# Second attention's preamble: row totals taken from the raw rows on TensorE, and the first step's projections and keys moved in among the statistics

## The edit

The normalising pass over the chunks is gone. TensorE now multiplies the raw rows by a matrix `spread` that holds rstd/512 of each row in the column of its item, and the shifts (minus mean times rstd), summed per item, are added afterwards. Item 0's rows are loaded after chunk 1 and normalised, transposed and projected between the chunks; K of item 0 is split, written and stacked before the gates, V of item 0 is copied out before them, and only Q of item 0 (its evacuation needs the gates) is split, written and stacked after them. The rows of item 1 are loaded behind the last chunk and normalised on ScalarE ahead of the Sqrt of chunk 4. The steps begin with step 1.

```diff
@@ SyncE
             for c in range(CHUNKS):
                 if c >= XC:
                     sp.wait_ge(mean_used, c - XC + 1)
                 sp.dma_start(xc[:, c % XC, :, :], x_v[:, c * CH:(c + 1) * CH, :]).then_inc(loaded[c % XC], 16)
-            rows_in(0)
+                if c == 1:
+                    rows_in(0)
+            rows_in(1)
             sp.wait_ge(bsplit, 1)
...
-            sp.wait_ge(free_ok, 1)
+            def parts_of(q):
+                for i in range(3):
+                    sp.dma_start(parts[0, i, 2 * q:2 * q + 2].rearrange("j p n -> p j n"), qp[:, i, 2 * q:2 * q + 2, :]).then_inc(parts_out, 16)
+
+            sp.wait_ge(keys_out, 1)
+            parts_of(1)
+            sp.wait_ge(mean_used, CHUNKS)
+            sp.wait_ge(parts_out, 48)
+            for g in range(2):
+                stack(0, g, 1)
...
+            sp.wait_ge(q_parts, 1)
+            parts_of(0)
+            sp.wait_ge(parts_out, 96)
+            for g in range(2):
+                stack(0, g, 0)
+            sp.wait_ge(free_ok, 1)
+            rows_in(2)
             steps(step)
@@ GpSimd
+            def splits(lo, hi, done):
...
+            pool.wait_ge(keys_hi, 1)
+            splits(2, 4, keys_out)
+            pool.wait_ge(qk_hi, 1)
+            splits(0, 2, q_parts)
@@ ScalarE
-            for c in range(CHUNKS):
+            def deviation(c):
                 act.wait_ge(varok, c + 1)
                 nc.scalar.activation(rstd[:, c * CH:(c + 1) * CH], tmp[:, 0, c * CH:(c + 1) * CH], ACT.Sqrt).then_inc(sdok, 1)
+            deviation(0)
+            deviation(1)
...
+            normalise(0)
+            deviation(2)
+            act.wait_ge(xt_ps, 1)
+            nc.scalar.copy(xT[:, :, :], p_t[:, 0:2, :]).then_inc(xt_ok, 1)
+            deviation(3)
+            normalise(1)
+            deviation(4)
+            deviation(5)
+            act.wait_ge(qk_ev, 2)
+            nc.scalar.copy(flat(qp[:, 0, 2:4, :]), flat(qf[:, 2:4, :])).then_inc(keys_hi, 1)
+            deviation(6)
+            deviation(7)
@@ VectorE
             stats(0)
             for c in range(CHUNKS):
                 if c + 1 < CHUNKS:
                     stats(c + 1)
-                dve.wait_ge(sdok, c + 1)
-                of = rstd[:, c * CH:(c + 1) * CH]
-                ch.then(V.reciprocal(of, of))
-                for t in range(CH):
-                    at = c * CH + t
-                    V.tensor_scalar(xc[:, c % XC, t, :], xc[:, c % XC, t, :], mean[:, at:at + 1], rstd[:, at:at + 1], ALU.subtract, ALU.mult).then_inc(normed, 1)
...
+                if c == 4:
+                    dve.wait_ge(g_in, 112)
+                    evacuate(2)
+                    evacuate(3)
+                rescale(c)
+                if c == 5:
+                    for i in range(BT):
+                        dve.wait_ge(v_ps, i + 1)
+                        V.tensor_copy(vw[:, i, :], p_p[:, i % 2, 0:D]).then_inc(v_ev, 1)
...
+            evacuate(0)
+            evacuate(1)
+            V.tensor_copy(flat(ng[:, :, :]), p_s[:, 2, 256:256 + BATCH * HEADS]).then_inc(free_ok, 1)
@@ new on VectorE
+            def rescale(c):
+                dve.wait_ge(sdok, c + 1)
+                of = slice(c * CH, (c + 1) * CH)
+                ch.then(V.reciprocal(rstd[:, of], rstd[:, of]))
+                V.scalar_tensor_tensor(mean[:, of], mean[:, of], -1.0, rstd[:, of], ALU.mult, ALU.mult).then_inc(shifts, 1)
+                for b in range(c * CH // BT, (c + 1) * CH // BT):
+                    V.tensor_scalar(spread[:, BT * b:BT * b + BT, b], rstd[:, BT * b:BT * b + BT], 1.0 / SEQ, None, ALU.mult).then_inc(normed, 1)
@@ TensorE
-            for b in range(BATCH):
-                pe.wait_ge(normed, BT * (b + 1))
-                for i in range(BT):
-                    last = mm(p_p[0:BATCH, 1, 0:D], sel[:, 15 - b:31 - b], xc[:, b // 2 % XC, BT * (b % 2) + i, :], start=b + i == 0, stop=b == BATCH - 1 and i == BT - 1)
-                if b % 2:
-                    last.then_inc(mean_used, 1)
+            def totals(c):
+                pe.wait_ge(normed, CH // BT * (c + 1))
+                for n in range(c * CH, (c + 1) * CH):
+                    last = mm(p_t[0:BATCH, 2, 0:D], spread[:, n, :], xc[:, c % XC, n % CH, :], start=n == 0, stop=n == TILES - 1)
+                last.then_inc(mean_used, 1)
+
+            pe.wait_ge(wt_ok, 7)
+            pe.wait_ge(staged, BT)
...
+            totals(0)
+            totals(1)
+            pe.wait_ge(xt_ok, 1)
...
+            totals(2)
+            totals(3)
+            for i in range(BT):
+                if i >= 2:
+                    pe.wait_ge(v_ev, i - 1)
...
+                if i == 1:
+                    totals(4)
+                    totals(5)
+            totals(6)
+            totals(7)
```

More of the change, by code:

```diff
@@ L1588, in stage_b @@
         take = lambda lo, n, parts_=P: pool_[0:parts_, lo:lo + n]
-        sel = take(0, 31)
+        shs = take(0, 8, BATCH)
         hb = take(32, 4)
@@ L1602, in stage_b @@
         gch = take(920, D, BATCH)
+        spread = take(1400, TILES * BATCH).rearrange("p (t b) -> p t b", b=BATCH)
+        msum = take(1400 + TILES * BATCH, BATCH)
         gdiag = take(1180, BATCH * HEADS, BATCH).rearrange("p (b h) -> p b h", b=BATCH)
@@ L1612, in stage_b @@
                  "suf_ps suf_ev ct_ps ct_ok ctx_ok o_ps o_ev s_ps smax t_ps exp_ev pv_ps m_ok mt_ps mt_ok "
-                 "m_in parts_out xr_in x_out w_ready w_exp ones_in mean_used xb_in back_ps back_ev sw_ok vg_ok ot_ok heads_on out_seen vs_ok shifts dch pch").split()
+                 "m_in parts_out xr_in x_out w_ready w_exp ones_in mean_used xb_in back_ps back_ev sw_ok vg_ok ot_ok heads_on out_seen vs_ok shifts keys_hi keys_out msum_ok dch pch").split()
         S_ = {n: sem(n) for n in names}
@@ L1617, in stage_b @@
          suf_ps, suf_ev, ct_ps, ct_ok, ctx_ok, o_ps, o_ev, s_ps, smax, t_ps, exp_ev, pv_ps, m_ok, mt_ps, mt_ok,
-         m_in, parts_out, xr_in, x_out, w_ready, w_exp, ones_in, mean_used, xb_in, back_ps, back_ev, sw_ok, vg_ok, ot_ok, heads_on, out_seen, vs_ok, shifts, dch, pch) = [S_[n] for n in names]
+         m_in, parts_out, xr_in, x_out, w_ready, w_exp, ones_in, mean_used, xb_in, back_ps, back_ev, sw_ok, vg_ok, ot_ok, heads_on, out_seen, vs_ok, shifts, keys_hi, keys_out, msum_ok, dch, pch) = [S_[n] for n in names]
         stacked = [[sem(f"stacked{par}_{g}") for g in range(2)] for par in range(2)]
@@ L1629, in steps @@
         def steps(step):
-            step(0, 0, proj=True, s=False, t=False, fin=False)
             step(1, 1, proj=True, s=True, t=False, fin=False)
@@ L1642, in _, with rows_in, stack @@
         def _(sp):
+            def rows_in(k):
+                wait(sp, staged, BT * k)
+                sp.dma_start(xb[:, :, :], x_v[:, BT * k:BT * k + BT, :]).then_inc(xb_in, 16)
+            def stack(par, g, q):
+                to, order = ((qs, SPLIT_Q), (ks, SPLIT_K))[q]
+                for i, part in enumerate(order):
+                    sp.dma_start(to[i * HD:(i + 1) * HD, par, g * SH:(g + 1) * SH, :],
+                                 r_view[par, part, q, :, g * SH:(g + 1) * SH, :]).then_inc(stacked[par][g], 16)
             for c in range(CHUNKS):
@@ L1646, in _ @@
                 sp.dma_start(xc[:, c % XC, :, :], x_v[:, c * CH:(c + 1) * CH, :]).then_inc(loaded[c % XC], 16)
-            def rows_in(k):
-                wait(sp, staged, BT * k)
-                sp.dma_start(xb[:, :, :], x_v[:, BT * k:BT * k + BT, :]).then_inc(xb_in, 16)
-            rows_in(0)
+                if c == 1:
+                    rows_in(0)
+            rows_in(1)
             sp.wait_ge(bsplit, 1)
-            sp.wait_ge(const, 6)
+            sp.wait_ge(const, 5)
             for i in range(3):
@@ L1673, in step @@
                 if proj:
-                    sp.wait_ge(parts_out, 16 * k + 16)
+                    sp.wait_ge(parts_out, 16 * k + 96)
                     for g in range(2):
@@ L1677, in step @@
                             sp.wait_ge(t_ps, H2 * (k - 2) + 2 * SH * (g + 1))
[L1678 to L1681, removed]
+                        for q in range(2):
+                            stack(par, g, q)
                 if fin:
@@ L1684, in step @@
                     sp.sem_inc(out_seen, 1)
-            sp.wait_ge(free_ok, 1)
+            def parts_of(q):
[7 more added lines that the diff above has]
+                stack(0, g, 1)
             for par in range(2):
                 sp.dma_start(ks[KR:KM, par, :, :].rearrange("p h (i n) -> p (h i) n", n=P), ones_b[0:3, :].unsqueeze(1).to_broadcast([3, HEADS * BT, P])).then_inc(ones_in, 16)
-            rows_in(1)
+            sp.wait_ge(wt_ok, 7)
+            sp.wait_ge(q_parts, 1)
[5 more added lines that the diff above has]
+            rows_in(2)
             steps(step)
@@ L1699, in _ @@
             ch.mark(pool.memset(vg[:, :, :, :], 0.0))
-            ch.mark(pool.memset(sel, 0.0))
+            ch.mark(pool.memset(spread, 0.0))
```

(120 more changed lines are left out.)

## What the kernel has to compute

```python
def _L0_attn_b_ref(x, ...):                      # x is already layer-normalised
    Q = (x @ wq.T + bq).reshape(b, l, h, hd)...  # K and V alike
    scores = Q K^T / scale, causal
    xm = x.mean(axis=1)                          # mean over the 512 rows of a batch item
    policy_w = softmax(gelu(xm @ sw1.T + sb1) @ sw2.T + sb2)
    hid = gelu(einsum('bd,pcd->bpc', xm, pw1) + pb1)
    gates = softmax(einsum('bpc,phc->bph', hid, pw2) + pb2)
    head_gates = einsum('bp,bph->bh', policy_w, gates)
    scores = scores * head_gates[:, :, None, None]
    attn = softmax(scores); out = attn V; return out @ wo.T + bo
x = x + _L0_attn_b_ref(_layernorm(x), ...)       # x: 16 items x 512 rows x 256
```

## The kernel as it stood

| | |
|---|---|
| median of 3 runs | 2783.81 us (2783.43 to 2785.92) |
| profiled execution | 2777.32 us, span 2775.6 us |
| PE / DVE / ACT / POOL busy over the span | 89% / 54% / 34% / 31% |
| stage b begins (first chunk's load issued) | 1082.07 us from the span's start |
| first scores of item 0 | 1216.79 us |

### Its profile

The page is one execution under the profiler, slowest core; times in us unless marked ns, Lnnn a source line. Parts: engine busy times, 40 slices in busy tenths (PEclk is TensorE's granted clock), DMA queues, the critical chain, the costliest instruction groups (busy, mean ns, idle before and its releaser), DMA issues. The chain is left out here.

```text
span 2775.6 us, 38333 instructions
## 1 busy us (share of the span) xinstructions
PE 2467.2 (89%) x14146; PEld 1563.9 (56%) x14146; DVE 1491.1 (54%) x3735; ACT 950.6 (34%) x1630; POOL 851.6 (31%) x781
## 2 busy tenths in 40 slices
PE   6889999649999996659999999999997658999998
PEld 3444444436666664326666666666664655666665
DVE  5999999822222223646677766776673462222221
ACT  4555555411010100204555545554444450110100
POOL 2556666631111111033423333232411161111111
PEclk9999999869999998859999999999999558999999
DMA  9000001032332323285566666667550742332321
GB/s 270 16 27 34 33 34 36 31 114 93 110 116 97 131 93 113 71 144 93 102 121 108 111 113 119 111 103 116 92 93 24 253 171 74 113 109 96 123 93 51
DMA packets 224166, 274.23 MB, mean 99 GB/s; under 512 B 20679, under 2 KB 203717, under 8 KB 224018
## 3 DMA queue, kind: packets, MB, share of 16 engines
q1 hardware_dynamic: 206790, 236.21, 35.4%
q0 software_dynamic: 12592, 33.26, 3.3%
q10 hardware_dynamic: 4636, 2.79, 0.4%
HBM read 180.04 MB, written 92.67 MB: 98 GB/s over the span
## 5 line engine op out<-in xcount | busy, mean ns | idle before, releaser
L1952 DVE TENSOR_REDUCE b_mneg<-b_p_s 128x1 f32<-128x512 f32 (+3 forms) x1024 | 416.8, 483 | 58.4 <-PE b_p_s L2124 58.4
L1826 ACT ACTIVATE b_pt<-b_p_t 128x512 f32<-128x512 f32 (+1 forms) x512 | 339.7, 703 | 252.6 <-PE b_p_t L2136 252.6
L2123 PE MATMUL b_p_s<-b_ks,b_qs 96*128 96x512 bf16 (+3 forms) x1024 | 241.8, 311 | 23.8 <-DMA b_ks<-parts 23.8
L2135 PE MATMUL b_p_t<-b_qs,b_ks 99*128 99x512 bf16 (+3 forms) x1024 | 232.2, 301 | 7.9 <-ACT b_pt L1826 7.1
L1010 PE MATMUL m_p_h<-m_xeT,m_w 128*128 128x512 f32 x512 | 225.0, 598 | 4.6 <-DMA m_w<-in_L_ffn_w 4.6
L1019 PE MATMUL m_p_y<-m_w,m_hT 128*128 128x256 f32 x1024 | 225.0, 380 | 1.5 <-issue 0.8
L1461 PE MATMUL n_p_y<-n_w,n_hT 128*128 128x256 f32 x1024 | 225.0, 380 | 1.5 <-issue 0.8
L1452 PE MATMUL n_p_h<-n_xeT,n_w 128*128 128x512 f32 x512 | 224.6, 597 | 0.9 <-DVE n_xeT L1346 0.9
L1019 PEld LDWEIGHTS m_p_y<-m_w,m_hT 128*128 128x128 f32 x1024 | 193.2, 190 | 30.9 <-issue 5.3
L1461 PEld LDWEIGHTS n_p_y<-n_w,n_hT 128*128 128x128 f32 x1024 | 193.2, 190 | 30.9 <-issue 5.2
L2124 PE MATMUL b_p_s<-b_mask_s,b_ident_b 128*128 128x128 bf16 x1024 | 192.7, 225 | 0.0
(11 more groups left out here) (388 smaller groups left out, 4465.9 us busy)
## 6 DMA issues: line engine op xcount, KB each, us to landing
m_w<-in_L_ffn_w SPq DMA_DIRECT2D x32, 1024.0 KB, 8.6
n_w<-in_L_ffn_w SPq DMA_DIRECT2D x32, 1024.0 KB, 8.5
parts<-b_qp SPq DMA_DIRECT2D x16, 1536.0 KB, 6.0
b_qs<-parts SPq DMA_DIRECT2D x192, 128.0 KB, 4.6
b_ks<-parts SPq DMA_DIRECT2D x192, 128.0 KB, 7.3
rows<-a_zero SPq DMA_DIRECT2D x16, 520.0 KB, 11.8
m_xe<-rows SPq DMA_DIRECT2D x16, 520.0 KB, 3.5
n_xe<-rows SPq DMA_DIRECT2D x16, 520.0 KB, 3.5
```

The lines of the kernel that those rows point to most:

```text
L1826: nc.scalar.activation(pt[:, g, lo:hi], p_t[:, :, :].rearrange("p a n -> p (a n)")[:, lo:hi], ACT.Exp).then_inc(exp_ev, 1)
L1952: red = lambda i, src: V.tensor_reduce(to(i), src, AX.X, ALU.max, negate=True)
L2123: mm(p_s[:, m, lo:hi], query(i), keys(i), start=True, stop=False, skip_group_check=True)
L2135: mm(p_t[:, bank, lo:lo + SEQ - j * P], key(j), queries(j), start=True, stop=False, skip_group_check=True)
```

## Timing with the edit

Run time went down by 0.55%.

The changed kernel took 2765.12 us (median; 2762.91 to 2774.43, 6 runs) against 2783.62 us before. The ratio is 0.9945, 95% interval [0.9934, 0.9956], so by the ratio it is faster by 15.3 us (12.2 to 18.4); the two medians lie 18.5 us apart.

What follows compares the result with a forecast made beforehand. It took one serial chain, from the second attention's start to its first scores, as the bound: 36 us saved behind the totals less 19 lost ahead, about 16 gained, so 2768 us, between 2758 and 2780.

Steps and rivals of the forecast that it cites:

- Behind the totals 36 us are saved: From totals to first scores: 10.6 + 1.6 + 7.2 + 15.1 = 34.5 us instead of 70.8.
- From the totals to the cast: Gates 10.6 us, plus about 1.6 for evacuating Q; the 15.5 us front otherwise leaves the path.
- the cast to the store's issue: Cast and splits of item 0: with K done early, half of 14.5 us is left, 7.2.
- store and stacking: Before item 0's first scores: with K done early, half of 30.2 us is left, 15.1.
- the totals come 19 us later: Ahead of the totals: waits from the engines' orders outweigh the removed 2.67 us a chunk; totals near 1165.
- The four last chunks' totals take 5.3 us each: After chunk 4's Sqrt near 1140: four totals at a partly lowered clock, V's products and copies about 4 us.
- From the first scores on every step is as before: After the first scores nothing changes, so what the first scores gain, the end gains.
- The way to the other side: Waits compound with TensorE at its lower clock throughout; totals end 40 us late, time 2788 us; slower 0.05.

Runs made afterwards that it cites:

- the weighted sums alone: Kernel before with raw rows times rstd/512 on TensorE and no normalising pass; item 0's front, keys and queries stay behind the gates: 2776.92 us, ratio 0.9982.

## Looking back

### Why the prediction was right

The change made the kernel 15.3 us faster (ratio 0.9945, 0.9934 to 0.9956) because it shortened the chain behind the row totals by 33.3 us (70.77 to 37.46 us from the totals to the first scores), against totals that come 19.4 us later (63.95 to 83.36 us from the stage's start) and 4.0 us lost in step 2. The prediction was 16 us, 2768 us; measured were 2765.12 us.

That the 16 us came out so near is in part luck. The prediction's own sum, 36 less 19, is 17 and was put down as 16. In the two profiled executions the stage gained only 9.6 us (33.3 less 19.4, 4.0 and 0.3), and 2.0 us more lie ahead of it, in work that the change does not touch. The rest up to 15.3 us stands in no trace: the profiled execution of the kernel before, at 2777.32 us, was 6.3 us quicker than that kernel's median, and the last steps of the stage, unchanged code, took 157.72 to 162.43 us from one profiled execution to another.

1. *Behind the totals 36 us are saved, since normalising, transposing and projecting item 0 leaves the path and only the queries are left to split, store and stack.* Right: 33.3 us. It is this part of the change that does it: from the totals to the first scores took 70.8 us before, 72.9 with the weighted sums alone, 37.1 with item 0's work and keys moved but the normalising pass kept, and 37.5 with both. From the totals to the cast took 11.6 us (12.2 forecast), the cast to the store's issue 7.7 (7.2), store and stacking 18.2 (15.1). Halving the data did not halve store and stacking (30.2 us before): the time from the store to the first read's issue went from 5.9 to 3.7 us, and that from there to the scores from 24.3 to 14.5. Whether a part of the reads does not shrink or they ran slower here, no run shows.

2. *The removed pass is not won ahead of the totals, since the engines' orders add waits, and the totals come 19 us later.* Right, in the sum and in the step named for it: ScalarE normalises item 1, whose rows come behind the last chunk, ahead of the Sqrt of chunk 4, so that VectorE stood 12.17 us. With that normalising moved behind the last Sqrt and nothing else edited, the totals came 11.2 us earlier and the kernel took 2757.44 us (ratio to the kernel before 0.991, 0.9892 to 0.9927). The other 8.2 us no run takes apart; in that run's trace VectorE waits 5.25 and 3.99 us for loads whose buffer earlier totals had to free, and 4.13 us for item 0's V products.

3. *The four last chunks' totals take 5.3 us each, 21 in all, and the products and copies of item 0's V between them 4: 25 us.* Nearly right in the sum, by other terms. From the start of chunk 4's totals to the reading of the totals took 27.0 us: the totals themselves 17.9 (5.67, 3.63 and 8.57 for two), the V products 2, and 7.0 in which TensorE waited for VectorE, 2.32 ahead of chunk 5 and 4.64 ahead of the last two. These waits the prediction did not have. The second comes from the V copies ahead of the last chunk's statistics in VectorE's list. The first comes from the keys' splits that the change puts on GpSimd among the statistics: two VectorE operations of 0.16 and 0.17 us took 2.10 us each, until GpSimd's operation was over. So VectorE lost 3.9 us; that 2.3 of them reached the totals is an estimate from TensorE's wait, since no run removes the hold alone. The Trainium skill, "SBUF — State Buffer", section "Who interferes with whom", says that VectorE and GpSimd share a pair of ports as an exclusive lock, which an instruction holds to its end and which VectorE needs for an operation with two inputs in SBUF or in a two-port mode. The traces here agree: an operation with two inputs and one from SBUF to SBUF were held (whether the second ran in a two-port mode the trace does not say), and the statistics, which have one input, took 2.71 us beside GpSimd as without it.

4. *From the first scores on every step is as before.* Wrong by 4.0 us. Item 2's rows were now loaded behind the reads that stack item 0's queries, ScalarE waited 23.3 us for them and so cast item 1 late, whose stacking then stood ahead of step 2's row maxima in SyncE's queue; TensorE waited 4.67 us for these. With the load moved ahead of the queries' parts, the stretch from the first scores to step 3's store was 110.89 us, as before the change (114.84 with it). The size varies: in two more executions with the late load TensorE waited 1.23 and 5.41 us there. The end of the run with the earlier load did not follow: it took 2765.49 us, and the 4 us were lost again in the stage's last steps, where 10 us ran at a granted clock of 0.69 where the changed kernel had 0.99; one execution does not settle the cause.

How much each part is worth: with the weighted sums alone the kernel was 5.0 us faster than before (ratio 0.9982, 0.9971 to 0.9993), with item 0's work and keys moved but the normalising pass kept 5.3 us (0.9981, 0.9970 to 0.9992), with both 15.3 us. By the first scores, from the stage's start, the gains are 6.3, 3.6 and 13.9 us, so together they bring 4.0 us more than their sum. The trace offers one reason, which no run isolates: with both the early keys and the normalising pass, the pass over chunk 4 collides with GpSimd's splits and takes 8.28 us instead of 2.67.

The way to the other side that the prediction named, TensorE at its lower clock throughout the statistics and the totals 40 us late, did not come: in three stretches from 20 us into the stage to the totals the granted clock was 0.91, 0.93 and 0.85 of full speed. It was lowest, 0.69, in the 10 us from 1130 to 1140, in which TensorE waited for chunk 4 and was busy 3.55 us.

### What to carry to other kernels

When work is moved ahead of a serial chain, follow each engine's list, not only the data: one ScalarE instruction that waits for a late load, put ahead of a small Sqrt, cost 11.2 us at the totals. One load put behind a store and twelve reads in its queue held a step later on: that stretch took 111.8, 114.8 and 115.7 us in the three executions with the late load, 110.9, 110.9 and 111.9 without. Do not price half the data at half the time: it still took 18.2 of 30.2 us to store and stack. A pass that is removed from an engine is worth only what the engine does not then spend waiting for the loads: 21.4 us of passes over eight chunks (8 x 2.67) brought the totals forward by 8.4 us.

### What the runs showed of the hardware

While GpSimd ran two-input operations on rows of 1024 elements (2.12 to 2.16 us each), some VectorE operations lasted until the GpSimd operation's end and others were left alone: 0.17 us became 2.10 us, eight operations that take 2.67 us together took 8.28 us, and the statistics of a chunk stayed at 2.71 us. The held operation is shown as busy, with a long duration, and not as idle, so it does not stand in the list of waits. Three reads of 16 KB issued directly behind 24 stacking transfers of 128 KB landed after 13.5, 16.1 and 16.6 us in three executions, and after 2.1 and 2.2 us where the queue had been free for 12 us or so. And the same code from the last parts' store to the start of the next stage took 157.72 to 162.43 us in six executions; in the one with item 2's rows loaded earlier, at 161.45 us, 10 us of it ran at a granted clock of 0.69, where the changed kernel's, at 157.72 us, ran at 0.99.
